# Pad rows by static stores during sampling, one more low part ahead of the expert loop, and the first eight tiles weighted on ScalarE

**Profile.** The page is one execution under the profiler, slowest core; times in us unless marked ns, Lnnn a source line. Parts: engine busy times, 40 slices in busy tenths (PEclk is TensorE's granted clock), DMA queues, the critical chain, the costliest instruction groups (busy, mean ns, idle before and its releaser), DMA issues. The chain is left out here.

```text
span 285.0 us, 5013 instructions
## 1 busy us (share of the span) xinstructions
PE 252.9 (89%) x1468; PEld 202.5 (71%) x1469; DVE 201.5 (71%) x501; ACT 143.0 (50%) x252; POOL 96.2 (34%) x100
## 2 busy tenths in 40 slices
PE   7669899998997999998487899999999999999960
PEld 5457756654564789997365688777898888888850
DVE  0375876669689889897890599998666767576740
ACT  0162877665215786545419436744636354454520
POOL 3110353234012110117783032533443525353442
PEclk9988999999999899999759999999999999999985
DMA  7399990000029001104474923333333332434221
GB/s 213 87 347 372 386 370 12 0 0 2 0 79 349 17 0 37 39 1 134 153 198 120 312 38 49 57 44 52 57 44 68 46 58 53 56 57 56 38 32 23
DMA packets 24084, 28.89 MB, mean 101 GB/s; under 512 B 4096, under 2 KB 18944, under 8 KB 23936
## 3 DMA queue, kind: packets, MB, share of 16 engines
q1 hardware_dynamic: 16880, 20.25, 22.2%
q0 software_dynamic: 4368, 6.96, 13.7%
q10 hardware_dynamic: 2816, 1.43, 2.1%
HBM read 21.05 MB, written 7.59 MB: 100 GB/s over the span
## 5 line engine op out<-in xcount | busy, mean ns | idle before, releaser
L495 POOL DMA_INDIRECT out<-tiles,ids x23 | 43.3, 1883 | 76.8 <-DMA out<-tiles,ids 48.8
L1264 ACT ACTIVATE parts<-wo_all 128x1024 fp32r (+1 forms) x23 | 24.4, 1062 | 47.5 <-PE bank L993 47.5
L1743 DVE TENSOR_TENSOR parts<-wo_all,parts 128x1024 fp32r<-128x1024 f32 x23 | 28.2, 1226 | 11.6 <-ACT parts L1264 11.5
L960 PE MATMUL bank<-high,parts 128*128 (+1 forms) x92 | 31.0, 418 | 0.9 <-ACT parts L1270 0.9
L528 PE MATMUL bank<-pad_rows 128*128 128x256 f32 x90 | 26.5, 447 | 2.9 <-POOL pad_rows L423 1.1
L964 PE MATMUL bank<-high,parts 128*128 (+1 forms) x92 | 29.0, 396 | 0.0
L450 POOL TENSOR_TENSOR parts<-wv_all,parts 64x512 fp32r<-64x512 f32 x12 | 15.7, 1312 | 35.6 <-DVE parts L1377 24.0
L1396 DVE TENSOR_TENSOR wo_all<-bank,wo_all 128x512 f32<-128x512 f32 x36 | 23.0, 685 | 6.7 <-PE bank L617 5.3
L443 POOL TENSOR_TENSOR rstd<-var_e,neg_half 128x2 f32<-128x2 f32 (+2 forms) x13 | 9.9, 762 | 45.8 <-DVE var_e L1500 24.0
L528 PEld LDWEIGHTS bank<-pad_rows 128*128 128x128 f32 x90 | 19.6, 225 | 6.6 <-DMA routed<-xrow,slot 1.2
L460 POOL DMA_INDIRECT routed<-xrow,slot x16 | 18.7, 1171 | 12.1 <-DVE slot L1639 7.6
(11 more groups left out here) (196 smaller groups left out, 558.7 us busy)
## 6 DMA issues: line engine op xcount, KB each, us to landing
wg_all<-in_w_gate SPq DMA_DIRECT2D x8, 512.0 KB, 9.8
wv_all<-in_w_value SPq DMA_DIRECT2D x8, 512.0 KB, 11.5
wo_all<-in_w_out SPq DMA_DIRECT2D x8, 512.0 KB, 6.8
tiles<-routed SPq DMA_DIRECT2D x24, 132.5 KB, 2.1
sel_om_sb<-in_sel POOLq DMA_DIRECT2D x1, 1152.0 KB, 7.0
x_sb<-in_x SPq DMA_DIRECT2D x4, 256.0 KB, 5.5
out<-t_tok SPq DMA_DIRECT2D x4, 256.0 KB, 2.4
routed<-pad_rows SPq DMA_DIRECT2D x5, 132.5 KB, 4.6
```

Source lines behind the costliest of these rows:

```text
L495: pool.indirect_dma_start(out, bass.IndirectOffsetOnAxis(ap=ids[:, slot_:slot_ + 1], axis=0), y_moe[:, slot_, :], None, compute_op=ALU.add ...
L960: pe.matmul(o, xgT[:, slot_, 0, k * P:(k + 1) * P], w_high(k), start=(k == 0), stop=False)
L1264: act.activation(wo_r[:, 0, :], wo_all[:, bass.ds(e * (FT * C), FT * C)], ACT.Copy).then_inc(S["wo_hi"], 1)
L1743: dve.tensor_tensor(wo_r[:, 1, :], wo_all[:, bass.ds(e * (FT * C), FT * C)], wo_r[:, 0, :].bitcast(F32), ALU.subtract).then_inc(S["wo_lo"], 1)
```

**Starting point.**

| | before |
|---|---|
| median of 3 runs | 284.61 us (283.38 to 284.95) |
| profiled execution, its own time | 286.85 us |
| profiled execution, span | 285.0 us |
| TensorE busy | 252.9 us (89%) |
| VectorE busy | 201.5 us (71%) |
| ScalarE busy | 143.0 us (50%) |
| GpSimd busy | 96.2 us (34%) |
| share of the chain that ended last: DMA `out<-tiles,ids` | 23% |
| weighting on VectorE, L1772, 128x256 from PSUM | 23 times, mean 483 ns |
| a plain 128x256 copy from PSUM on ScalarE, L1270, inside the loop | 0.39 us |
| one low part of 128x1024 on VectorE, L1447 | 1.2 us |
| DMA rate, 49 to 78 us of the span | near 0 GB/s |
| granted clock, 134 to 143 us and 143 to 152 us | 0.79 and 0.64 |
| granted clock, 152 to 200 us | 1.00 |

**Reference program.**

```python
probs = softmax(xf @ gate_w + expert_bias)           # xf: 1024 tokens x 256
rw, sel = top_k(probs, 2); rw = rw / (rw.sum(-1) + 1e-8)
combine[token, sel] += rw                            # 8 experts
for e in range(8):
    hidden = silu(xf @ w_gate[e]) * (xf @ w_value[e])    # 256 -> 512
    out += combine[:, e] * (hidden @ w_out[e])           # 512 -> 256
```

**Change tried.** Pad rows fill all of `routed` ahead of time by nine static stores, and the stores whose place depends on the counts go away; scatters wait for the static stores. Landed scatters are counted on three semaphores (tiles 0 to 5, tile 6, tile 7); VectorE's low parts wait for tile 6. Five low parts instead of four are made before or in step 0. The weighting of the first eight tiles is done by ScalarE, ahead of its high part of `w_out`.

```diff
-        LOW_AHEAD, HIGH_AHEAD = 4, 12
-        LOW_OF = ((4,), (5, 6), (7, 8), (9,), (10, 11), (12, 13), (14, 15))
+        LOW_AHEAD, HIGH_AHEAD = 5, 12
+        LOW_OF = ((), (6,), (7, 8), (9,), (10, 11), (12, 13), (14, 15))
@@ sync
             sp.dma_start(routed[EMPTY:EMPTY + P, :], pad_rows[:]).then_inc(S["pad_st"], 16)
+            for e in range(NE):
+                region = routed[e * REGION:(e + 1) * REGION, :].rearrange("(a p) c -> p a c", p=P)
+                sp.dma_start(region, pad_rows[:].unsqueeze(1).broadcast_to([P, REGION // P, ROW])).then_inc(S["pad_st"], 16)
...
-            sp.wait_ge(S["pad_row_set"], 1)
-            for e in range(0, NE, 2):
-                row = sp.value_load(pad_row[0:1, e:e + 1], min_val=0, max_val=EMPTY - P)
-                sp.dma_start(routed[bass.ds(row, P), :], pad_rows[:]).then_inc(S["pad_st"], 16)
...
-            sp.wait_ge(S["pad_st"], 16 * (NE + 1))
-            sp.wait_ge(S["scat_done"], 16 * TT * TOPK)
+            sp.wait_ge(S["scattered"], 16 * TOPK * (TT - 2))
+            for i in (TT - 2, TT - 1):
+                sp.wait_ge(S[f"scattered_{i}"], 16 * TOPK)
@@ gpsimd
+            pool.wait_ge(S["pad_st"], 16 * (NE + 1))
             scatter(0)
...
-            pool.sem_inc(S["scat_issued"], 1)
@@ tensor
-            pe.wait_ge(S["pad_row_set"], 1)
-
-            keep_clock(12, 7)
-            pe.wait_ge(S["scat_issued"], 1)
+            pe.wait_ge(S["slot_set"], len(GROUPS))
+
+            keep_clock(5, 7)
+            pe.wait_ge(S["scattered"], 16 * TOPK * (TT - 2))
             keep_clock(3, 7)
-            pe.wait_ge(S["scat_done"], 16 * TT * TOPK)
+            pe.wait_ge(S["scattered_6"], 16 * TOPK)
+            keep_clock(3, 7)
+            pe.wait_ge(S["scattered_7"], 16 * TOPK)
             keep_clock(3, 7)
@@ scalar
-            act.wait_ge(S["pads_set"], 2)
-            act.wait_ge(S["pad_row_set"], 1)
-            for e in range(1, NE, 2):
-                row = act.value_load(pad_row[0:1, e:e + 1], min_val=0, max_val=EMPTY - P)
-                act.dma_start(routed[bass.ds(row, P), :], pad_rows[:]).then_inc(S["pad_st"], 16)
...
+            def weighted(j, odd, slot_, landed):
+
+                act.wait_ge(S[f"gx{slot_}"], landed)
+                wait_buffer(act, "add_turn", j)
+                act.wait_ge(S["yo_mm"], j + 1)
+                at = ORDER[j] + C + 1
+                act.activation(y_moe[:, odd, :], pb[6 + odd][:, 0:C], ACT.Copy,
+                               scale=xg[:, slot_, at:at + 1]).then_inc(S["yo_first"], 1)
...
                 for n in halves:
                     up_high(n)
+                if isinstance(s, int) and s <= NE:
+                    weighted(s - 1, 1 - odd, (s - 1) % NSLOT, landed_at(s - 1))
                 down_high(s)
@@ vector
-            dve.tensor_tensor(pad_row[:], count, r0[:, R_BASE:R_BASE + NE], ALU.add).then_inc(S["pad_row_set"], 1)
...
             def weighted(j, odd, slot_, landed):
                 if isinstance(j, int) and j < NE:
-                    e = ORDER[j]
-                else:
-                    e = dve.value_load(...)
+                    return
+                e = dve.value_load(...)
...
-            dve.wait_ge(S["scat_issued"], 1)
+            dve.wait_ge(S["scattered_6"], 16 * TOPK)
             for n in range(1, LOW_AHEAD):
                 up_low(n)
```

More of the change, by code:

```diff
@@ L262, in conv_attn_moe_kernel @@
         tile_e = sb("tile_e", [1, NX + 1], I32)
-        pad_row = sb("pad_row", [1, NE], I32)
         pad_rows = sb("pad_rows", [P, ROW])
@@ L279, in conv_attn_moe_kernel, with wait_output @@
         tr1 t_cp ln1_var ln1_rs ln1_ab xn1 qk_mm vo_mm fold_mm qk_hi vo_hi qk_lo vo_lo fold_set xt1 xt1_ev xt1_lo q_mm v_mm q_ev q_lo v_ev sc_mm nmax exp_a e_tr e_ev ctx_mm
-        t2_set ln2_var ln2_rs ln2_ab xn2 xt2 xt2_ev lg_mm lg_set lg_sub lg_exp picked_set rank_mm pos_set row_set slot_set cnt_mm table pad_row_set pads_set
-        t2_st pad_st scat_issued scat_done gx0 gx1 gx2 gx3 xg_mm xg_hi xg_lo up_hi up_lo g_mm u_mm silu h_set ht_mm ht_hi ht_lo wo_hi wo_lo yo_mm yo_ev ids_turn ids_set add_turn added
+        t2_set ln2_var ln2_rs ln2_ab xn2 xt2 xt2_ev lg_mm lg_set lg_sub lg_exp picked_set rank_mm pos_set row_set slot_set cnt_mm table pads_set
+        t2_st pad_st scattered scattered_6 scattered_7 gx0 gx1 gx2 gx3 xg_mm xg_hi xg_lo up_hi up_lo g_mm u_mm silu h_set ht_mm ht_hi ht_lo wo_hi wo_lo yo_mm yo_first yo_ev ids_turn ids_set add_turn added
         dve_chain zeros_set pool_z woff_z""".split()
         S = {n: ctx.enter_context(nc.semaphore(n)) for n in names}
+        def wait_output(engine, n):
+            if isinstance(n, int) and 0 < n <= NE:
+                engine.wait_ge(S["yo_first"], n)
+            elif not isinstance(n, int) or n > NE:
+                engine.wait_ge(S["yo_ev"], n)
         def wait_buffer(engine, name, n):
@@ L380, in _ @@
             sp.dma_start(out[T:T + P, :], t_tok[:, 0, :]).then_inc(S["t2_st"], 16)
-            sp.wait_ge(S["pad_row_set"], 1)
-            for e in range(0, NE, 2):
-                row = sp.value_load(pad_row[0:1, e:e + 1], min_val=0, max_val=EMPTY - P)
-                sp.dma_start(routed[bass.ds(row, P), :], pad_rows[:]).then_inc(S["pad_st"], 16)
             def load_rows(j, slot_, row):
                 wait_buffer(sp, "xg_mm", j - NSLOT + 1)
-                wait_buffer(sp, "yo_ev", j - NSLOT + 1)
+                wait_output(sp, j - NSLOT + 1)
                 wait_buffer(sp, "ids_set", j - NSLOT + 1)
@@ L452, in hats_low, with scattered_of @@
                 pool.wait_ge(S["hat_r_set"], 2 * (c + 1))
+            def scattered_of(i):
+                return f"scattered_{i}" if i >= TT - 2 else "scattered"
             def scatter(i):
@@ L460, in scatter @@
                     pool.indirect_dma_start(routed, bass.IndirectOffsetOnAxis(ap=slot[:, i, k:k + 1], axis=0), xrow[:, i, :],
-                                            None).then_inc(S["scat_done"], 16)
+                                            None).then_inc(S[scattered_of(i)], 16)
             inv_std("gn1", Q_GN1, B, 1)
@@ L485, in _ @@
                 scatter(i)
-            pool.sem_inc(S["scat_issued"], 1)
             def add(j, slot_):
-                pool.wait_ge(S["yo_ev"], j + 1)
+                wait_output(pool, j + 1)
                 pool.wait_ge(S["ids_set"], j + 1)
@@ L981, in down @@
                 o = pb[6 + slot_][:, 0:C]
-                wait_buffer(pe, "yo_ev", j - 1)
+                wait_output(pe, j - 1)
                 pe.wait_ge(S["ht_hi"], j + 1)
@@ L1196, in up_high @@
                 if n == 14:
-                    act.wait_ge(S["scat_done"], 16 * TT * TOPK)
+                    act.wait_ge(S["scattered"], 16 * TOPK * (TT - 2))
+                    for i in (TT - 2, TT - 1):
+                        act.wait_ge(S[f"scattered_{i}"], 16 * TOPK)
                 at = (2 * e + which) * CT * FE
@@ L1764, in weighted @@
                 if isinstance(j, int) and j < NE:
-                    e = ORDER[j]
-                else:
-                    e = dve.value_load(tile_e[0:1, bass.ds(j - NE, 1)], min_val=0, max_val=NE - 1)
+                    return
+                e = dve.value_load(tile_e[0:1, bass.ds(j - NE, 1)], min_val=0, max_val=NE - 1)
                 dve.wait_ge(S[f"gx{slot_}"], landed)
@@ L1772, in weighted @@
                 dve.tensor_scalar(y_moe[:, odd, :], pb[6 + odd][:, 0:C], xg[:, slot_, bass.ds(e + (C + 1), 1)], None,
-                                  ALU.mult).then_inc(S["yo_ev"], 1)
+                                  ALU.mult).then_inc(S["yo_ev"], NE + 1 if isinstance(j, int) and j == NE else 1)
             def step(s, odd, slot_, landed, halves=()):
```

**Effect.** Change in run time: -0.8%.

| | before | after |
|---|---|---|
| median | 285.28 us (282.73 to 287.59, 22 runs) | 282.56 us (280.63 to 288.14, 22 runs) |
| ratio after to before | | 0.992, 95% interval 0.9896 to 0.9943 |
| profiled execution, own time and span | 286.85 and 285.0 us | 282.50 and 280.6 us |
| TensorE, VectorE, ScalarE, GpSimd busy | 252.9, 201.5, 143.0, 96.2 us | 248.1, 198.2, 145.1, 93.2 us |
| chain share of DMA `out<-tiles,ids` | 23% | 21% |

The changed kernel is 0.8% faster, 2.3 us by the ratio (1.6 to 3.0 us by its interval). The ratio leaves out the few long executions of both kernels, and the profiled execution of before was one of those (286.85 us), so neither the medians nor the two spans must simply be subtracted. In it SyncE issued the load of `w3t` 2.4 us later, at 12.47 us against 10.04 us, and that lag is still there at the first scatter, 127.29 us against 124.81 us.

A forecast was written before the change was run, and what follows sets the result against it. Bounds: routed rows landing before tile 0, then the expert steps with their chain of adds. Terms -3.0 - 0.4 - 1.2 + 1.2 = -3.4 us took 284.6 to 281.2 us, range 279.4 to 284.4.

The forecast's parts named there:

- The last scatter starts 3.0 us earlier, all of it on the path: Before tile 0: with pad stores moved and VectorE held until tile 6 landed, last scatter starts at 148.02 instead of 151.03.
- The strongest way to the other side: four low parts hold the last scatter: Before tile 0: rows land 2 us later than before, time 286.2 us; slower by over 0.5% was given 0.08.
- The first weighting comes 0.4 us sooner: Start of the expert loop: the first weighting, delayed by a low part before, comes some 0.4 us sooner.
- Two intervals between adds fall from 5.57 towards 4.9 us, 1.2 us gained: Early expert steps: weighting off VectorE and one low part less in step 1 shorten two add intervals, 1.2 us gained.
- The ring grows by 0.4 us, three times, 1.2 us lost: Expert steps: ScalarE weighting ahead of its high part of w_out lengthens the 5.78 us ring by about 0.4, in three steps.
- After these the add chain rules as before: Later expert steps: the chain of adds into the output sets the pace as before, with no further gain or loss.
- The pads add no term: Ahead of the loop: the 9.8 MB of pads cost nothing, having the stretch up to 127 us.

**Why the prediction was right, and which of its terms were off.**

The prediction was 281.2 us from 284.6, -3.4 us or a ratio of 0.988, with a range of 279.4 to 284.4 us. Measured were 282.56 us and a ratio of 0.992 (0.9896 to 0.9943), which is -2.3 us: the right direction, inside the range, a third less than was forecast.

**The main cause of the gain is the earlier start of the expert loop, 3.46 us.** With nothing but static pad stores and VectorE's wait for tile 6 the kernel measured 0.9896 of before (0.9848 to 0.9943), and its last add started 3.40 us sooner after the first scatter (148.82 us against 152.22). The other two parts of the change add nothing to that; by the traces they take 1.4 us back as they were placed (last add at 150.19 us).

- *The last scatter starts 3.0 us earlier, all of it on the path.* Right, and the time gained was larger by luck: it started 20.69 us after the first scatter instead of 23.74, and the rows were loaded 3.46 us sooner, since the last scatter also landed faster (2.52 us against 2.94). But the prediction did not say which of its two causes did it, and it takes both. With VectorE's wait put alone into the kernel before no scatter was long any more (0.96 us instead of 3.98), and the time stayed at 1.0012 of before: the pad stores kept the DMA engines full (share 1.07 up to 149 us) and the last scatter took 5.70 us to land, where with the same wait and static stores it took 2.60 us. With the wait alone taken out of the changed kernel a scatter lasted 5.20 us beside VectorE's four low parts, and the time rose to 1.0125 of before. Static stores alone, with the three low parts of the kernel before beside the scatters, were not run; from the 3.98 us that three held a scatter and the 2.6 us of a landing without the late stores, an estimate is a gain of 0.3 us. The page *SBUF — State Buffer* of the Trainium skill, section "Who interferes with whom", says that VectorE and GpSimd share a port pair that one of them holds alone, and that a VectorE instruction with two SBUF inputs contends with a GpSimd instruction that reads SBUF. The low parts (two inputs in SBUF) and the scatters (row numbers in SBUF) are such a pair, and both traces agree. The same section of the Trainium skill reports a probe in which `tensor_tensor` did not stall a DMA; for these indirect ones the 5.20 us decide otherwise.
- *The strongest way to the other side: four low parts hold the last scatter.* It did not come about in the changed kernel. The last scatter started at 145.50 us, 0.42 us ahead of the first low part, and took its usual 0.96 us. That the mechanism is real is shown by the kernel without the wait, which loaded its rows 0.83 us later than the kernel before. By the same section of the Trainium skill the order of issue decides who blocks; the two starts, 0.42 us apart in the one trace and 0.25 us the other way round in the other (142.15 against 142.40 us), agree with that as to the scatter. They do not agree in two points. The low part that started 0.54 us before the scatter's end was not held by it (1.23 us, as its neighbours' 1.22). And the scatter that was held waited through all four low parts, though three of them started after it.
- *The first weighting comes 0.4 us sooner.* It was 0.23 us (first add -3.69 us against -3.46 at the load).
- *Two intervals between adds fall from 5.57 towards 4.9 us, 1.2 us gained* (its own figures give 1.3). This was the step that failed most. The first did fall, from 5.70 to 4.87 us, and it was the fifth low part that did it: with four it is 5.80 us. The second rose from 5.43 to 5.80 us, since step 2 still has a low part behind that of w_out and ScalarE now hands over the high part of w_out later. In sum 0.46 us came of it.
- *The ring grows by 0.4 us, three times, 1.2 us lost.* The ring is the round that sets a step with two low parts: ScalarE's high part of w_out, two low parts on VectorE, TensorE's products, and the next high part. The mechanism was right: it grew from 5.78 to 6.14 us (+0.36, 1.1 us in three). The loss was 1.72 us, since the adds before did not follow the ring at 5.78 us each: from the fourth to the seventh they took 16.72 us, 5.57 each, and now they take 18.44. (Before, the fourth add was late, held by the third, and the seventh early, as its step has no low part.) With the weighting on VectorE again those three took 16.57 us; with it on ScalarE but behind the high part, 17.45, at a ring of 5.82 us.
- *After these the add chain rules as before.* Nearly: it took over at the tenth add instead of the eighth. From the seventh to the tenth it is 15.84 us against 15.41, and that 0.4 us is still there at the last.
- *The pads add no term.* Right: from the load of `w3t` to the first `w_out` load, the stretch in which most of the 9.8 MB stream, it is 69.90 us with them and 70.01 without, and from there to the first scatter 44.87 and 44.81 us.

By the last add, the move of the weighting costs 1.64 us as it was made (150.19 us against 148.55 with it on VectorE) and the fifth low part brings 0.99 us with the move and nothing clear without it (0.27 us, between two traces of which one has an add that landed late). The times alone do not part these variants, whose intervals overlap; the traces do, one each.

**What to carry to other kernels.**

When an instruction is many times longer than its neighbours, look for what runs on the engine beside it, and for what fills the DMA behind it: here both delayed the same landing. With the wait alone nothing was gained (1.0012), and with both 1.0% (0.9896). Before moving work from the busiest engine to an idle one, follow the ring that sets the step: 0.4 us of work on an engine that is 52% busy lengthened every such step by 0.36 us because it was put ahead of the instruction for which the ring waits, and placed behind it, it lengthened them by 0.04 us. The last add then came within 0.12 us of where it is with that work on the busy engine: the move gained nothing in either place. Bulk stores whose place does not depend on data were free here where the DMA engines stood idle, though they are nine times as large as those they replace.

**What the runs showed of the hardware.**

- An indirect DMA issued by GpSimd was held through four VectorE subtractions that followed each other without a gap: 5.20 us instead of 0.96, with its end 0.83 us after the last of them. In the kernel before three held it for 3.98 us, again with its end 0.83 us after the last. The held one waited for the whole row of instructions and not for the one under way when it started.
- The adds of the loop look alike in small, though no run tests it: 2.43 us for the ninth add of the changed kernel, which started at 205.76 us just behind the low part of w_out that began at 205.53, against 1.56 us for those with no such neighbour.
- An indirect DMA that started among eight stores of 132.5 KB each took 5.70 us from its start to its landing, against 2.60 us without them.
- On ScalarE a 128x256 copy from PSUM took 0.39 us and the same with a scale read from SBUF 0.47 us, 0.08 us more. The page *ScalarE: Activation LUTs* of the Trainium skill, section "What ACT_TABLE_LOAD costs", gives 93 ns for each such operand; the rows come near it.
- Pad stores that filled the DMA engines for 40 us (share 1.00, 247 GB/s) left TensorE (38.90 us busy of 40, against 38.95), VectorE (29.03 against 28.50) and the granted clock (1.00) as they were.
- TensorE, granted 1.00 of its clock from 145 us on, did nothing for 4 us (to 150.53 us) and was then granted 0.50, 1.2 GHz, in the two microseconds from 151 us on, in which the loop began.
